# Two rows of a conditioned transformer block: the first row's quantising on ScalarE, the second row's gated unit earlier, and score matmuls of both rows mixed over TensorE's row groups

## Chip, cores and metric

The kernel runs on the 8 cores of one Trainium2 chip. Each core does two of the 16 batch entries ("rows" 0 and 1 below, each 128 positions by 128 features) and nothing is exchanged between cores. The metric is the time of one execution in microseconds of the slowest core.

## What is computed

Four stages follow each other, each conditioned on a small vector per batch entry:

```python
# L0: RMS norm scaled by cond, gated unit, activations quantised to 8 bits, ternary down weights
scale = cond @ norm_w.T + 1.0
h = x * (scale[:, None, :] * rsqrt(mean(x * x) + 1e-6))
val, gate = split(h @ up_w.T, 2)                 # 512 each
h = val * gelu(gate)
y = act_quant(h) @ weight_quant(down_w).T        # scale = 127 / max|h| per position
x = y + x
# L1: adaptive attention (16 heads of 8) and MLP (4 x 128)
g1, b1, g2, b2, a1, a2 = split(silu(t + c_embd) @ W_c.T + b_c, 6)
h = layernorm(x) * g1 + b1
o = softmax(q @ k.T / sqrt(8)) @ v
x = x + (o @ W_o.T + b_o) * a1
x = x + (gelu_tanh((layernorm(x) * g2 + b2) @ W_f1.T + b_f1) @ W_f2.T + b_f2) * a2
# L2: layernorm, a tanh bias;  L3: adapter whose weights depend on the batch entry
out = layernorm(x) * weight + bias + tanh(cond @ lin_w.T + lin_b)
x = x + relu(x @ (Wd + dWd).T + bd) @ (Wu + dWu).T + bu
```

## The kernel before

Every engine has one program, written out by hand, with semaphores between them. What stands where in these programs is the order of the work; no scheduler touches it. Positions lie on partitions for norms and statistics, features on partitions for products. Each of the two rows has four PSUM banks, BA to BD (`pb[0]`, `pb[1]`).

`up(b, j)` multiplies row b with the gate (j=1) or value (j=0) half of up_w. ScalarE's `gelu(b)` and VectorE's `hidden(b)` make the product, `largest`, `step` and `quantise` scale it and round it by adding 1536 in 16-bit floats, `turned_hidden(b)` transposes it (`hqT`) and `ternary_down(b)` multiplies it with the ternary weights. `first_residual`, `stats`, `moments` (VectorE), `root` (GpSimd) and `normed` (VectorE) make the normalised `xn`, `turned_norm` transposes it, ScalarE scales it to `h1T`.

The 16 heads are laid out as four strips j of 32 features, four heads c in each, so that a score matmul uses one strip: 32 rows of TensorE's array, called a row group here. `keys(b)` makes a masked copy `kTm` per head. `plain_scores(b, js)` gives, per strip, the scores of four heads (512 columns) with queries on partitions; `maxima(b, j)` takes the maximum of each query from them. The parts of the maxima (`mparts`) are transposed (`turned_maxima`, `maxT`). `turned_scores(b, js, cs)` gives the same scores with keys on partitions, 128 columns per head, and `less_maxima(b, half)` subtracts the maxima by a further product with a selection matrix. `exps(b, half)` is the exponential of two strips on ScalarE.
The per-entry adapter weights come from `adapter(n, steps)`, four steps of four matmuls on column groups for each of two matrices, which are placed between other matmuls. `gates(b)` and GpSimd's `gate_rows(b)` make a1 and a2 and the biases. `busy(n)` is a filler without a use of its result, as are the `WARM` matmuls at the start.

The stretch of TensorE's program that makes the scores stands in lines 549 to 573, VectorE's from first_residual(0) to its last maximum in lines 906 to 947.

Of the kernel before, what the change touches and what calls it, by code (L numbers as in the profile page):

```python
# [46 lines left out]
WARM = 6  # L47
# [19 lines left out]
def build_program(nc, t_in, out):  # L67
    ctx = ExitStack()
    with ctx:
# [133 lines left out]

        def turns_bank(n):

            return bank(1 - n, BD, S * D)
# [31 lines left out]
        def _(pool):  # L238
# [37 lines left out]
            def gate_rows(b):  # L276
# [6 lines left out]
                pool.wait_ge(s["arow_ready"], turn + 1)  # L283
# [56 lines left out]
        def _(pe):  # L340
# [32 lines left out]
            for n, c0 in enumerate((S_T1, S_LIN)):  # L373
# [3 lines left out]
            up(1, 1)  # L377

            pe.wait_ge(s["dsum_ready"], 1)
            pe.matmul(bank(1, BC, 1), ones[:, :], wmean[:, WM_SUM:WM_SUM + 1], start=True, stop=True  # L380
                      ).then_inc(s["dtot_done"], 1)

# [16 lines left out]
            def gates(b):  # L399

                pe.wait_ge(s[("cvec_ready", "wmean_ready")[b]], (1, 3)[b])
                pe.matmul(bank(1, (BD, BC)[b], 2 * D), z2[:, 3, b:b + 1].broadcast_to([P, P]), wb[:, W_C + 4 * D:W_C + 6 * D],
                          start=True, stop=True).then_inc(s["arow_done"], 1)
# [121 lines left out]
            def adapter_up(b):  # L525
# [3 lines left out]
            pe.wait_ge(s["ld_rows"], 16)  # L529
            pe.matmul(bank(0, BD, 4 * D), ident[:, 0:1].broadcast_to([P, P]), rows[:, R_BA:R_BA + 4 * D],  # L530
                      start=True, stop=True).then_inc(s["spread_done"], 1)
            turned_hidden(0)
            busy(1, 0, BA)
# [4 lines left out]
            busy(2, 0, BA)  # L538
# [32 lines left out]
            plain_scores(1, range(1, NJ))  # L571
            turned_scores(0, range(JH, NJ))
# [47 lines left out]
        def _(act):  # L620
# [39 lines left out]
            turned_hidden(0)  # L660
# [81 lines left out]
        def _(dve):  # L742
# [59 lines left out]
            hidden(0)  # L802
            largest(0)
            step(0)
            quantise(0)

            dve.wait_ge(s["dtot_done"], 1)
            total = bank(1, BC, 1)
# [218 lines left out]
```

## Time and profile before

| | |
|---|---|
| median of 2 runs | 52.5 us (52.44 to 52.55) |
| profiled execution | 51.92 us |
| its span, slowest core | 49.9 us (cores: 49.0 to 49.9) |
| TensorE matmul busy | 42.5 us, 85% |
| VectorE, ScalarE, GpSimd busy | 26.6, 21.8, 18.7 us |
| granted TensorE clock | 1.000 on seven cores, 0.997 on one |

The span runs from the first to the last instruction of a core; some 2.0 us of the execution lie around it. Busy shares are means over all stages, and say little here: the stages have different limits.

### The profile page before, as it was taken

The numbers are of one execution on the slowest core, as the hardware profiler recorded it, in microseconds if no ns is written. First come the engines' busy times: TensorE is split into PE (matmuls) and PEld (weight loads), VectorE is DVE, ScalarE is ACT, GpSimd is POOL, SyncE is SP. The second block draws the span as 40 slices with busy tenths as digits, with TensorE's granted clock in tenths as the row PEclk, the third lists the DMA queues.
The fourth block names the chain that finished last, engine by engine and source line by source line (L and its number), as shares of the span: only waits on it lengthen the run. The fifth ranks groups of instructions, "written<-read, shape, count | busy, mean of one in ns | idle before, by whom it ended". The sixth has DMA issues, their size and how long they took to land.

```text
span 49.9 us, 1192 instructions; the slowest of 8 cores (49.0 to 49.9 us)
## 1 busy us (share of the span) xinstructions
PE 42.5 (85%) x453; PEld 26.4 (53%) x453; DVE 26.6 (53%) x82; ACT 21.8 (44%) x49; POOL 18.7 (37%) x44
## 2 busy tenths in 40 slices
PE   3998806999799889898899999999999999996900
PEld 1334202645365643455664978869649559752800
DVE  2926000699888898698545891185934133240220
ACT  0194054357691562213344380699135529353200
POOL 3206880030150499734699008941204004072000
PEclk9999999999999999999999999999999999999999
DMA  0497699999989999999850000000000000300011
GB/s 0 124 221 47 204 319 299 301 335 269 309 309 288 358 352 328 348 309 299 268 187 9 0 0 13 0 0 0 13 0 0 0 7 0 97 9 0 0 52 53
DMA packets 2791, 7.14 MB, mean 143 GB/s; under 512 B 449, under 2 KB 1505, under 8 KB 2274
## 3 DMA queue, kind: packets, MB, share of 16 engines
q1 hardware_dynamic: 2496, 6.93, 48.5%
q10 hardware_dynamic: 290, 0.14, 1.3%
q8 instruction: 3, 0.05, 0.4%
q14 instruction: 2, 0.02, 0.1%
HBM read 6.68 MB, written 0.13 MB: 137 GB/s over the span
## 4 chain that ended last, share of the span: by engine, by line
PE 45%; DMA 12%; DVE 11%; POOL 10%; ACT 7%; issue 6%; SPq 2%; POOLq 0%; DVEq 0%
DMA wup<-valT_dram 12%; PE banks L462 5%; PE banks L414 5%; PE banks L500 4%; PE banks L483 4%; ACT probs L692 4%; PE banks L366 4%; PE banks L511 4%; POOL a_row L281 3%; PE banks L421 3%; POOL rstd L273 2%; PE banks L448 2%; ACT h1T L670 2%; POOL bias_o L284 2%; DVE xn L837 2%
## 5 line engine op out<-in xcount | busy, mean ns | idle before, releaser
L273 POOL TENSOR_TENSOR rstd<-mv,neghalf 128x1 f32<-128x1 f32 x6 | 3.3, 554 | 10.8 <-DVE mv L833 10.8
L366 PE MATMUL banks<-wup,hT 128*128 128x512 f32 x8 | 4.4, 631 | 2.0 <-DMA wup<-valT_dram 1.8
L857 DVE TENSOR_REDUCE nmax<-banks 128x4 f32<-128x512 f32 x8 | 5.2, 680 | 1.6 <-PE banks L448 1.6
L692 ACT ACTIVATE probs<-banks 128x1024 f32<-128x1024 f32 x4 | 4.0, 1023 | 3.9 <-PE banks L470 3.9
L462 PE MATMUL banks<-qT,kTm 32*128 32x128 f32 x64 | 4.2, 292 | 0.1
L462 PEld LDWEIGHTS banks<-qT,kTm 32*128 32x128 f32 x64 | 3.2, 185 | 1.6 <-issue 0.9
L773 DVE SCALAR_TENSOR_TENSOR hid<-banks,rinv,gate 128x512 f32<-128x512 f32 x2 | 1.5, 748 | 4.3 <-PE banks L366 4.3
L448 PE MATMUL banks<-kTm,qT 32*128 32x512 f32 x16 | 3.3, 630 | 0.2 <-DVE kTm L851 0.2
L828 DVE BATCH_NORM_STATS2 st<-banks 128x6 f32<-128x128 f32 x4 | 1.2, 300 | 4.3 <-PE banks L511 3.0
L349 PE MATMUL banks<-const-bfloat16-1.0 128*128 128x512 bf16 x6 | 2.7, 623 | 0.8 <-PEq L1019 0.8
L366 PEld LDWEIGHTS banks<-wup,hT 128*128 128x128 f32 x8 | 1.2, 189 | 3.2 <-issue 2.6
L344 PE MATMUL banks<-sel,identb 128*128 128x512 bf16 x9 | 2.7, 379 | 0.0
L483 PE MATMUL banks<-probs,ones_pad 128*32 128x128 f32 x64 | 2.6, 279 | 0.1
L879 DVE RECIPROCAL rden<-banks 128x128 f32<-128x128 f32 x2 | 1.9, 958 | 1.3 <-PE banks L483 1.3
L698 ACT ACTIVATE g2T<-banks,cpk 128x128 f32<-128x128 f32 x8 | 2.3, 369 | 0.8 <-PE banks L500 0.8
L837 DVE TENSOR_SCALAR xn<-banks,mv,rstd 128x128 f32<-128x128 f32 x4 | 1.5, 385 | 2.0 <-POOL rstd L273 2.0
L414 PE MATMUL banks<-wdu,hl 128*32 128x256 f32 x32 | 2.6, 391 | 0.0
L262 POOL TENSOR_SCALAR z<-z 128x2 f32<-128x2 f32 x2 | 0.4, 191 | 5.7 <-ACT z L655 2.9
L300 POOL TENSOR_TENSOR wf_s<-wc,a_row 128x512 f32<-128x512 f32 x2 | 2.5, 1261 | 0.0
L636 ACT ACTIVATE gate<-banks,rinv 128x512 f32<-128x512 f32 x2 | 1.4, 687 | 2.4 <-PE banks L366 2.4
L500 PEld LDWEIGHTS banks<-h2T,wc 128*128 128x128 f32 x16 | 1.9, 191 | 0.8 <-ACT h2T L670 0.4
L281 POOL TENSOR_TENSOR a_row<-a_raw,rowb 128x256 f32<-128x256 f32 x2 | 1.6, 809 | 1.9 <-ACT a_raw L713 1.9
(142 smaller groups left out, 96.1 us busy)
## 6 DMA issues: line engine op xcount, KB each, us to landing
wdd<-wdd_dram SPq DMA_DIRECT2D x2, 1024.0 KB, 12.0
wdu<-wdu_dram SPq DMA_DIRECT2D x2, 1024.0 KB, 16.4
wb<-wb_dram SPq DMA_DIRECT2D x1, 576.0 KB, 7.5
wc<-wc_dram SPq DMA_DIRECT2D x1, 576.0 KB, 12.5
wup<-gateT_dram SPq DMA_DIRECT2D x1, 256.0 KB, 3.7
wup<-valT_dram SPq DMA_DIRECT2D x1, 256.0 KB, 6.2
wdown<-downT_dram SPq DMA_DIRECT2D x1, 256.0 KB, 6.0
wa<-wa_dram SPq DMA_DIRECT2D x1, 256.0 KB, 18.8
```

The lines of the kernel that those rows point to most:

```text
L273: pool.tensor_tensor(rstd[:, n, b:b + 1], mv[:, n, b, 1:2], neghalf[:, 0:1], ALU.pow).then_inc(s[f"rstd{k}_ready"], 1)
L281: pool.tensor_tensor(a_row[:, b].rearrange("p a d -> p (a d)"), a_raw[:, b, :], row(R_BA, 2 * D), ALU.add).then_inc(s["arow_ready"], 1)
L344: pe.matmul(bank(b, i, NC * P), identb[:, :], sel[:, :, :].rearrange("p c k -> p (c k)"), start=True, stop=True)
L349: pe.matmul(bank(0, BD, NC * P), one[:, 0:P], one, start=True, stop=True)
L366: pe.matmul(bank(b, j, FF), hT[:, b, :], wup[:, j * FF:(j + 1) * FF], start=True, stop=True).then_inc(s["u_done"], 1)
L414: mm = pe.matmul(dst[j * STRIP:(j + 1) * STRIP, :], hl[:, o:o + STRIP], w[:, i, j, :], start=(i == 0), stop=(i == GI - 1))
L448: pe.matmul(bank(b, j, NC * P), qT[strip(j), b, :], kTm[strip(j), b].rearrange("p c k -> p (c k)"), start=True, stop=True).then_inc(s["s_d ...
L462: pe.matmul(bank(b, j, P, c * P), kTm[strip(j), b, c, :], qT[strip(j), b, :], start=(c == 0), stop=False)
L483: mm = pe.matmul(pb[b][c * STRIP:(c + 1) * STRIP, (BA, BB)[den], 0:P], w, probs[:, b, slot, c * P:(c + 1) * P], start=(slot == 0), stop=(s ...
L500: pe.matmul(hidden_bank(b, c), wc[:, W_F1 + c * D:W_F1 + (c + 1) * D], h2T[:, b, :], start=True, stop=True).then_inc(s["f1_done"], 1)
L692: act.activation(probs[:, b, js, :], pb[b][:, js, :], ACT.Exp, scale=SM_SCALE).then_inc(s["probs_ready"], 1)
L857: dve.tensor_reduce(nmax[:, b, j], pb[b][:, j, :].rearrange("p (c k) -> p c k", k=P), AX_X, ALU.max, negate=True).then_inc(s["max_ready"], 1)
```

## The change

The first row's quantising (`hq`) moves from VectorE to ScalarE, and the second row's gelu goes behind the first row's `hqT` copy there. The spread of four bias rows is split in two. On VectorE the second row's `hidden`, `largest`, `step` and quantising go ahead of the first row's `keys`. On TensorE the second row's `turned_hidden` and `ternary_down` go ahead of the adapter steps, the first row's turned scores all go behind the second row's keys, and are mixed with the second row's plain scores, which are made in the order of strips 2, 3, 0, 1. Three fillers go and one warm matmul is added. In the last part the second row's denominators go ahead of the first row's attention_out, and the adapter steps are grouped anew. GpSimd's steps are reordered to match.

```diff
-WARM = 6
+WARM = 7
@@ gpsimd
             root(0, 0)
             gate_rows(1)
+            gate_biases(1)
+            root(0, 1)
+            pool.wait_ge(s["xn1_ready"], 2)
             gate_rows(0)
+            pool.wait_ge(s["mparts_ready"], 1)
+            gate_biases(0)
             residual_bias(0)
-            root(0, 1)
             residual_bias(1)
-            pool.wait_ge(s["mparts_ready"], 1)
             scaled_out(0)
             scaled_out(1)
             scaled_mlp(0)
+            pool.wait_ge(s["mparts_ready"], 2)
             scaled_mlp(1)
-            pool.wait_ge(s["mparts_ready"], 2)
@@ tensor
+            spread(0)
+            turned_hidden(0)
+            spread(1)
             ternary_down(0)
             up(1, 0)
...
+            turned_norm(0, 0, BC, "xn1_ready", "xn1T_done")
             gates(1)
-            turned_norm(0, 0, BC, "xn1_ready", "xn1T_done")
-            gates(0)
             keys_in(0)
             queries_in(0)
             values_in(0)
+            turned_hidden(1)
             plain_scores(0, range(NJ))
-            pe.wait_ge(s["araw_ready"], S)
-            turned_hidden(1)
+            ternary_down(1)
+            gates(0)
+            pe.wait_ge(s["araw_ready"], 1)
             pe.wait_ge(s["hl_ready"], 2)
-            adapter(0, range(0, 1))
-            ternary_down(1)
-            adapter(0, range(1, GI))
-            turned_scores(0, range(0, JH), range(0, 2))
+            adapter(0, range(0, 3))
             turned_norm(0, 1, BC, "xn1_ready", "xn1T_done")
-            turned_scores(0, range(0, JH), range(2, 3))
+            adapter(0, range(3, GI))
             keys_in(1)
             queries_in(1)
+            values_in(1)
             turned_maxima(0)
-            values_in(1)
+            pe.wait_ge(s["araw_ready"], S)
+            turned_scores(0, range(0, JH), range(0, 2))
+            plain_scores(1, range(2, 3))
+            turned_scores(0, range(0, JH), range(2, 3))
+            plain_scores(1, range(3, NJ))
             turned_scores(0, range(0, JH), range(3, NC))
+            less_maxima(0, 0)
+            turned_scores(0, range(JH, NJ), range(0, 1))
             plain_scores(1, range(0, 1))
-            less_maxima(0, 0)
-            plain_scores(1, range(1, NJ))
-            turned_scores(0, range(JH, NJ))
+            turned_scores(0, range(JH, NJ), range(1, 2))
+            plain_scores(1, range(1, 2))
+            turned_scores(0, range(JH, NJ), range(2, NC))
             less_maxima(0, 1)
@@
             attention_residual(0)
+            values(1, 1, 1, "den_done")
             attention_out(0)
-            values(1, 1, 1, "den_done")
             values(1, 0, 0, "pv_part")
             values(1, 1, 0, "pv_done")
             attention_residual(1)
+            attention_out(1)
             adapter(1, range(0, 1))
             turned_norm(1, 0, BB, "xn2_ready", "xn2T_done")
-            attention_out(1)
             adapter(1, range(1, 2))
             mlp_in(0)
+            turned_norm(1, 1, BB, "xn2_ready", "xn2T_done")
             mlp_residual(0)
-            adapter(1, range(2, 3))
-            turned_norm(1, 1, BB, "xn2_ready", "xn2T_done")
+            adapter(1, range(2, GI))
             mlp_out(0)
-            adapter(1, range(3, GI))
@@ scalar
+            act.wait_ge(s["qs_ready"], 1)
+            act.activation(hq[:, 0, :], hid[:, 0, :], ACT.Copy, bias=ROUND16, scale=qs[:, 0:1]
+                           ).then_inc(s["hq_ready"], 1)
+            turned_hidden(0)
             gelu(1)
-            act.wait_ge(s["spread_done"], 1)
-            act.copy(rowb[:, :], bank(0, BD, 4 * D)).then_inc(s["rowb_ready"], 1)
-            turned_hidden(0)
             act.wait_ge(s["z2_ready"], 1)
             act.activation(z2[:, 1, :], z2[:, 0, :], ACT.Tanh, scale=0.5).then_inc(s["th2_ready"], 1)
+            act.wait_ge(s["spread_done"], 2)
+            act.copy(rowb[:, :], bank(0, BD, 4 * D)).then_inc(s["rowb_ready"], 1)
@@ vector, last part
             inverse_sums(0)
             attended(0)
+            inverse_sums(1)
             second_stats(0)
-            inverse_sums(1)
+            attended(1)
             normed(1, bank(0, BC), 0)
-            attended(1)
```

VectorE, from behind the first row's moments to the second row's residual (x1 from banks1); before:

```order
L914 TENSOR_SCALAR hl<-cpk 32x2 x4
L920 TENSOR_TENSOR cvec<-banks1,cpk 128x8
L837 TENSOR_SCALAR xn<-x1,mv,rstd 128x128
L773 SCALAR_TENSOR_TENSOR hid<-banks1,rinv,gate 128x512
L779 TENSOR_REDUCE amax<-hid 128x1
L851 SCALAR_TENSOR_TENSOR kTm<-banks0,cpk,mask 128x512
L785 TENSOR_SCALAR s127<-amax 128x1
L790 RECIPROCAL qs<-s127 128x1
L792 TENSOR_SCALAR hq<-hid,qs 128x512
L799 TENSOR_SCALAR osc<-s127,wmean 128x1
L857 TENSOR_REDUCE nmax<-banks0 128x4 x2
L843 SCALAR_TENSOR_TENSOR x1<-banks1,osc,x 128x128
```

The same stretch now:

```order
L791 SCALAR_TENSOR_TENSOR hid<-banks1,rinv,gate 128x512
L852 TENSOR_SCALAR xn<-x1,mv,rstd 128x128
L930 TENSOR_TENSOR cvec<-banks1,cpk 128x8
L797 TENSOR_REDUCE amax<-hid 128x1
L803 TENSOR_SCALAR s127<-amax 128x1
L808 RECIPROCAL qs<-s127 128x1
L936 TENSOR_SCALAR hq<-hid,qs 128x512
L866 SCALAR_TENSOR_TENSOR kTm<-banks0,cpk,mask 128x512
L814 TENSOR_SCALAR osc<-s127,wmean 128x1
L943 TENSOR_SCALAR hl<-cpk 32x2 x4
L873 TENSOR_REDUCE nmax<-banks0 128x4
L858 SCALAR_TENSOR_TENSOR x1<-banks1,osc,x 128x128
```

The second row's hid, amax and hq now all stand ahead of the first row's keys (kTm), hl behind them, and one maximum instead of two ahead of the second residual.

TensorE, from the transposed maxima of the first row (mparts) to its last turned scores; maxT,sel subtracts the maxima, kTm,qT are plain scores, qT,kTm turned ones, banks0 the first row and banks1 the second. Before:

```order
L454 MATMUL banks0<-identb,mparts 128x128
L434 MATMUL banks1<-wb,h1T 128x128
L435 MATMUL banks1<-rows,ident 128x128
L462 MATMUL banks0<-qT,kTm 128x128 x2
L448 MATMUL banks1<-kTm,qT 128x512
L470 MATMUL banks0<-maxT,sel 128x128 x8
L448 MATMUL banks1<-kTm,qT 128x512 x3
L462 MATMUL banks0<-qT,kTm 128x128 x8
L470 MATMUL banks0<-maxT,sel 128x128 x8
```

Now:

```order
L463 MATMUL banks0<-identb,mparts 128x128
L471 MATMUL banks0<-qT,kTm 128x128 x4
L457 MATMUL banks1<-kTm,qT 128x512
L471 MATMUL banks0<-qT,kTm 128x128 x2
L457 MATMUL banks1<-kTm,qT 128x512
L471 MATMUL banks0<-qT,kTm 128x128 x2
L479 MATMUL banks0<-maxT,sel 128x128 x8
L471 MATMUL banks0<-qT,kTm 128x128 x2
L457 MATMUL banks1<-kTm,qT 128x512
L471 MATMUL banks0<-qT,kTm 128x128 x2
L457 MATMUL banks1<-kTm,qT 128x512
L471 MATMUL banks0<-qT,kTm 128x128 x4
```

Three plain scores of the second row stood together; now each of the four stands alone between turned scores of the first row that use other row groups.

## Rows read from the trace of the kernel before

**Rows 1.** The page's granted clock in 40 slices (tenths), and TensorE's timeline.

```profile
PEclk9999999999999999999999999999999999999999
0.76 2.72 PE L349 MATMUL banks<-const-bfloat16-1.0 128*128 128x512 bf16 x6 [0.76 <-PEq L1019]
...
7.93 1.10 PE L366 MATMUL banks<-wup,hT 128*128 128x512 f32 x2 [1.84 <-DMA wup<-valT_dram]
```

**Rows 2.** Chain that ended last: start us, length us, what.

```profile
22.60 0.48 DVE xn L837
...
28.74 1.03 ACT probs L692
...
29.82 0.73 PE banks L462 x16
...
31.61 1.03 ACT probs L692
```

**Rows 3.** Timelines of TensorE, VectorE and ScalarE: start, length, instruction [idle before <-releaser].

```profile
13.02 0.40 PE L395 MATMUL banks<-down,hqT 128*128 128x128 f16 x4 [0.26 <-DVE down L816]
...
11.04 0.48 DVE L792 TENSOR_SCALAR hq<-hid,qs 128x512 f16<-128x512 f32 x1
...
8.14 0.63 ACT L647 ACTIVATE down_abs<-wdown 128x512 f32<-128x512 f32 x1 [1.26 <-DMA wdown<-downT_dram]
...
10.71 0.69 ACT L636 ACTIVATE gate<-banks,rinv 128x512 f32<-128x512 f32 x1 [0.55 <-PE banks L366]
...
12.21 0.60 ACT L641 ACTIVATE hqT<-banks 128x512 f16<-128x512 f16 x1
...
13.47 1.28 ACT L664 ACT_TABLE_LOAD   x1
```

**Rows 4.** The chain, then timelines of VectorE and TensorE, 13 to 25 us.

```profile
13.41 0.91 PE banks L366 x2
...
17.22 0.75 DVE L851 SCALAR_TENSOR_TENSOR kTm<-banks,cpk,mask 128x512 f32<-128x512 f32 x1 [0.21 <-PE banks L426]
...
18.27 0.61 DVE L792 TENSOR_SCALAR hq<-hid,qs 128x512 f16<-128x512 f32 x1
...
19.18 1.29 DVE L857 TENSOR_REDUCE nmax<-banks 128x4 f32<-128x512 f32 x2 [0.19 <-PE banks L448]
20.84 0.35 DVE L843 SCALAR_TENSOR_TENSOR x<-banks,osc,x 128x128 f32<-128x128 f32 x1 [0.37 <-PE banks L395]
...
24.66 0.75 DVE L851 SCALAR_TENSOR_TENSOR kTm<-banks,cpk,mask 128x512 f32<-128x512 f32 x1 [0.57 <-PE banks L426]
...
20.42 0.38 PE L395 MATMUL banks<-down,hqT 128*128 128x128 f16 x4 [0.21 <-ACT hqT L641]
```

**Rows 5.** The score stretch: TensorE's timeline, VectorE's, and the chain.

```profile
25.59 0.59 PE L448 MATMUL banks<-kTm,qT 32*128 32x512 f32 x1
25.60 0.28 PE L470 MATMUL banks<-maxT,sel 32*128 32x128 bf16 x2
26.02 0.59 PE L448 MATMUL banks<-kTm,qT 32*128 32x512 f32 x1
...
26.64 0.69 DVE L857 TENSOR_REDUCE nmax<-banks 128x4 f32<-128x512 f32 x1 [1.11 <-PE banks L448]
27.63 1.89 DVE L857 TENSOR_REDUCE nmax<-banks 128x4 f32<-128x512 f32 x3 [0.30 <-PE banks L448]
...
27.59 0.89 PE banks L462 x16
```

**Rows 6.** Timelines of TensorE and VectorE, 33 us to the second MLP output.

```profile
33.99 0.64 PE L483 MATMUL banks<-probs,ones_pad 128*32 128x128 f32 x16
...
42.30 1.06 PE L511 MATMUL banks<-wf_s,g2T 128*128 128x128 f32 x8
...
34.71 0.96 DVE L879 RECIPROCAL rden<-banks 128x128 f32<-128x128 f32 x1
35.58 0.31 DVE L837 TENSOR_SCALAR xn<-banks,mv,rstd 128x128 f32<-128x128 f32 x1
```

More of the change, by code:

```diff
@@ L202, in maxima_bank, with gate_bank @@
             return pb[0][:, BC, :].bitcast(BF16)[:, 0:P]
+        def gate_bank(b):
+            return bank(1, (BB, BD)[b], 2 * D)
         def turns_bank(n):
@@ L282, in gate_rows, with gate_biases @@
                                    row(R_BA, 2 * D), ALU.add).then_inc(s["arow_ready"], 1)
-                pool.wait_ge(s["arow_ready"], turn + 1)
+            def gate_biases(b):
+                pool.wait_ge(s["arow_ready"], S - b)
                 pool.tensor_tensor(bias_o[:, b, :], row(R_BO), a_row[:, b, 0, :], ALU.mult).then_inc(s["bias_ready"], 1)
@@ L376, in _ @@
             mm.then_inc(s["vec1_done"], 1)
-            up(1, 1)
+            pe.wait_ge(s["hT_ready"], 2)
             pe.wait_ge(s["dsum_ready"], 1)
@@ L381, in _ @@
                       ).then_inc(s["dtot_done"], 1)
+            up(1, 1)
             def turned_hidden(b):
@@ L399, in gates @@
             def gates(b):
-                pe.wait_ge(s[("cvec_ready", "wmean_ready")[b]], (1, 3)[b])
-                pe.matmul(bank(1, (BD, BC)[b], 2 * D), z2[:, 3, b:b + 1].broadcast_to([P, P]), wb[:, W_C + 4 * D:W_C + 6 * D],
+                pe.wait_ge(s["cvec_ready"], 1)
+                pe.matmul(gate_bank(b), z2[:, 3, b:b + 1].broadcast_to([P, P]), wb[:, W_C + 4 * D:W_C + 6 * D],
                           start=True, stop=True).then_inc(s["arow_done"], 1)
@@ L527, in adapter_up, with spread @@
                 pe.matmul(bank(b, BA), dT[:, b, :], w_sum[:, 1, b, :], start=False, stop=True).then_inc(s["up_done"], 1)
-            pe.wait_ge(s["ld_rows"], 16)
-            pe.matmul(bank(0, BD, 4 * D), ident[:, 0:1].broadcast_to([P, P]), rows[:, R_BA:R_BA + 4 * D],
-                      start=True, stop=True).then_inc(s["spread_done"], 1)
-            turned_hidden(0)
-            busy(1, 0, BA)
+            def spread(n):
+                pe.wait_ge(s["ld_rows"], 16)
+                pe.matmul(bank(0, BD, 2 * D, 2 * D * n), ident[:, 0:1].broadcast_to([P, P]),
+                          rows[:, R_BA + 2 * D * n:R_BA + 2 * D * (n + 1)], start=True, stop=True
+                          ).then_inc(s["spread_done"], 1)
             pe.wait_ge(s["ld_wt2"], 16)
@@ L537, in _ @@
             pe.matmul(cb[:, 0:S], wt2[:, :], z1[:, 3, :], start=True, stop=True).then_inc(s["vec2_done"], 1)
-            busy(2, 0, BA)
+            spread(0)
+            turned_hidden(0)
+            spread(1)
             ternary_down(0)
@@ L712, in gates @@
                 act.wait_ge(s["arow_done"], S - b)
-                act.copy(a_raw[:, b, :], bank(1, (BD, BC)[b], 2 * D)).then_inc(s["araw_ready"], 1)
+                act.copy(a_raw[:, b, :], gate_bank(b)).then_inc(s["araw_ready"], 1)
             normed(0, G1, BC, "xn1T_done", h1T, "h1T_ready")
@@ L718, in _ @@
             placed_values(0)
+            turned_hidden(1)
             gates(0)
-            turned_hidden(1)
+            normed(1, G1, BC, "xn1T_done", h1T, "h1T_ready")
             adapter_turns(0)
-            normed(1, G1, BC, "xn1T_done", h1T, "h1T_ready")
             queries(1)
@@ L786, in step, with inverse_step @@
                                   ).then_inc(s["s127_ready"], 1)
-            def quantise(b):
+            def inverse_step(b):
                 dve.wait_ge(s["s127_ready"], b + 1)
                 dve.reciprocal(qs[:, b:b + 1], s127[:, b:b + 1]).then_inc(s["qs_ready"], 1)
-                dve.wait_ge(s["qs_ready"], b + 1)
-                dve.tensor_scalar(hq[:, b, :], hid[:, b, :], qs[:, b:b + 1], ROUND16, ALU.mult, ALU.add
-                                  ).then_inc(s["hq_ready"], 1)
             def out_step(b):
@@ L804, in _ @@
             step(0)
-            quantise(0)
+            inverse_step(0)
             dve.wait_ge(s["dtot_done"], 1)
@@ L855, in maxima @@
             def maxima(b, j):
-                dve.wait_ge(s["s_done"], NJ * b + j + 1)
+                dve.wait_ge(s["s_done"], NJ * b + (j + JH * b) % NJ + 1)
                 dve.tensor_reduce(nmax[:, b, j], pb[b][:, j, :].rearrange("p (c k) -> p c k", k=P),
@@ L909, in _ @@
             moments(0, 0)
+            hidden(1)
+            normed(0, x1[:, 0, :], 0)
+            dve.wait_ge(s["cvec_done"], 1)
+            dve.tensor_tensor(cvec[:, :, :], cb[:, 0:4 * S].rearrange("p (n b) -> p n b", b=S),
+                              vec(V_BC, 4).unsqueeze(2).broadcast_to([P, 4, S]), ALU.add).then_inc(s["cvec_ready"], 1)
+            largest(1)
+            step(1)
+            inverse_step(1)
+            dve.wait_ge(s["qs_ready"], 2)
+            dve.tensor_scalar(hq[:, 1, :], hid[:, 1, :], qs[:, 1:2], ROUND16, ALU.mult, ALU.add
+                              ).then_inc(s["hq_ready"], 1)
+            keys(0)
+            out_step(1)
             dve.wait_ge(s["ld_cpk"], 16)
@@ L917, in _ @@
                     h.then_inc(s["hl_ready"], 1)
-            dve.wait_ge(s["cvec_done"], 1)
-            dve.tensor_tensor(cvec[:, :, :], cb[:, 0:4 * S].rearrange("p (n b) -> p n b", b=S),
-                              vec(V_BC, 4).unsqueeze(2).broadcast_to([P, 4, S]), ALU.add).then_inc(s["cvec_ready"], 1)
-            normed(0, x1[:, 0, :], 0)
-            hidden(1)
-            largest(1)
-            keys(0)
-            step(1)
-            quantise(1)
-            out_step(1)
             maxima(0, 0)
-            maxima(0, 1)
             first_residual(1)
@@ L938, in _ @@
             moments(0, 1)
+            maxima(0, 1)
+            normed(0, x1[:, 1, :], 1)
             maxima(0, 2)
-            normed(0, x1[:, 1, :], 1)
             maxima(0, 3)
@@ L945, in _ @@
             maxima_turned(0)
-            for j in range(NJ):
+            for j in (2, 3, 0, 1):
                 maxima(1, j)
```

1 line of the change is left out of this document (removed).

## The prediction

> **What bounds the kernel now.** I read the chain that ended last first, then the timelines of the engines from 8 us on, where each instruction's time and the wait ahead of it stand. Up to 7.9 us the core waits for a weight transfer: the first matmul with valT has 1.84 us of idle time ahead of it [rows 1]. From there TensorE works almost without a gap, but what it works on is set by a few handovers: the second row's normalised input leaves VectorE at 22.60, the second half of the first row's exponentials starts at 28.74, and only behind those can the second row's turned scores start, at 29.82 [rows 2]. So a gain has to bring that 29.82 forward, and has to survive the stretch from there to the second row's MLP output, whose matmuls start at 42.30 [rows 6]. Everything behind 42.30 is untouched.
>
> **Start-up.** One more warm matmul: six take 2.72 us [rows 1], so one costs 0.45 us on TensorE. It lies ahead of the 1.84 us wait for valT, which hides it. Cost 0; without that cover 0.45 us.
>
> **First row quantised on ScalarE.** VectorE loses a 0.48 us instruction. ScalarE's nearest row is down_abs, 512 elements from SBUF, 0.63 us [rows 3]. The path becomes: scale ready 11.04, quantise 0.63, handover to TensorE about 0.15 (my estimate; the wait ahead of the 20.42 matmuls, a handover from ScalarE, is 0.21 [rows 4]), transposes 0.40 (as the four ternary matmuls, of the same shape), hqT copy 0.60, handover 0.15: 12.97, where the ternary matmuls start at 13.02 now. VectorE had been what they waited for (0.26 us, the row says), so the 0.48 us that leave VectorE turn into 0.05: ScalarE's path is next. Bounds: 0.15 earlier if the quantising takes no longer than hqT, 0.15 later if it takes gate's 0.69 and both handovers 0.21.
>
> The second row's gate (0.69) now stands behind hqT, so it ends at 13.5. Then come the tanh of z2, which was done by 13.47, the start of the table load, and is now 0.3 later (the condition vectors with it by some 0.2), rowb, and the load, 1.28 us [rows 3]: ScalarE is free at about 15.8, when the first row's transposed norm arrives. No slack there: whatever ScalarE takes longer is paid once by h1T, but see the next step. Splitting the spread matmul and dropping three fillers adds and frees TensorE time that is idle anyway: 0.
>
> **Second row's GLU forward on VectorE.** hid of the second row can start when its value matmul ends, 13.41 + 0.91 = 14.32: 0.75, as kTm, an instruction of the same form. Then come (shorter ones estimated) norm 0.3, cvec 0.15, absolute maximum 0.65, as a maximum of 512, two tiny steps 0.35, quantise 0.61 [rows 4], and gaps of 0.04: the first row's keys can start on VectorE at 17.4, or 17.2 where the second quantising takes 0.48 as the first did. They start at 17.22 now. So the forward move costs the first row nothing or 0.2 us; I take 0.05. Its profit is elsewhere: the second row's ternary matmuls no longer stand behind the adapter at 20.42 but right behind the first row's plain scores, at about 19.25. They stop being what the second residual waits for. What is late next is the first maximum on VectorE, which ends at 19.83 (two take 1.29 from 19.18 [rows 4]): the residual starts at 19.9 instead of 20.84, a gain of 0.94. The steps from there to the second norm are the same, so the norm goes from 22.60 to 21.7. Behind it stand two maxima and the two parts of the maxima, where there was one maximum: 0.45 + 2 x 0.66 + 0.4 = 2.2, so the second row's keys are made from 23.87 instead of 24.66, **0.8 us** earlier. This is a VectorE without a gap from 19.3 to 24.8.
>
> **The mix.** Now one plain-score matmul, 512 columns in two passes on one row group, starts at 25.59, its second pass at 26.02, and a maximum of it can start at 26.64, 1.05 us after the first pass. Sixteen turned passes on two groups take 0.89 [rows 5]. From 25.59 on the subtracting matmuls of another group run from 25.60, beside the first plain pass and ahead of the second, so groups do work beside each other and one group's queue does not hold up the others at once. With that, the first half is turned scores from 24.2 (0.89), subtracting 0.2, and beside them plain scores of groups 2 and 3 from 24.68: done at 25.5. The second half is as long, behind the plain pass on its groups: done at 26.6. Exponentials run 25.6 to 26.62 and 26.62 to 27.65, where the second starts at 28.74 now: 2.1 us earlier. But the second row's turned scores also need its four maxima: the first from 24.68 + 1.05 = 25.73, then four at 0.63 (three take 1.89 [rows 5]) to 28.25, and 0.06 to hand over. So 29.82 becomes **28.3**, a gain of 1.5. VectorE is the one that is late there; ScalarE would have allowed 27.8.
>
> The Trainium skill (TensorE: Matmul & The Clock Gate, Part 3, What overlaps and what doesn't) speaks against this: matmuls start and end in program order and are never reordered. The rows here differ, since subtracting matmuls start between the two passes of a plain one that stands ahead of them. By the rule the mix would give the second rival below.
>
> **The tail.** From here I count in today's times. The second row's last denominators now stand ahead of the first row's attention_out. They need the last exponentials, which start one length behind 31.61 and end about 33.6, so they start at 33.7, where they start at 33.99 behind attention_out now. Sixteen passes show 0.64, of which some 0.18 is the end of the last; so attention_out follows at 34.25, some 0.65 later than now. On VectorE the second reciprocal (0.96) goes ahead of the first row's statistics, so the first row's norm moves from 35.58 to 36.45 [rows 6]. TensorE fills this with work it has to do anyway (values, the x1b product, one adapter step), but waits about 0.1 for the second row's attended values and 0.15 for h2T. Two adapter steps now side by side save one change of tile shape; a norm behind mlp_in costs as much. The second row's MLP output starts at 42.5 instead of 42.30: **0.2 us lost**. Bounds: 0, if the filling is complete, and 0.87, the whole delay of the norm.
>
> **GpSimd's** moves: the second row's root comes ahead of the first row's gate row and biases, which end well before 30 us, and are wanted at 31.7. scaled_mlp(1) and the base weights stand behind the second row's maxima parts, as base did, 1.3 us earlier than now; root(1, 0) is queued behind them and would be delayed one for one if they ran late. Cost 0.
>
> **Sum:** -1.5 + 0.2 = -1.3 us. The profiled execution took 51.92, of which 49.9 is span and 2.0 lies around it: it would become 48.6 + 2.0 = 50.6. The median before is 52.5, 0.6 above the profiled execution; on its scale the forecast is **51.2 us**, 2.5% less. A measurement of this kernel can tell about 2% from no change, that is 1.05 us: below 51.45 counts as faster, above 53.55 as slower.
>
> **Rivals.** (a) The tail gives back more. Both rows now reach the output projection together, and if the norm's 0.87 us stays open beside TensorE, 0.65 of the gain goes: 51.85. For it: the first row's chain (reciprocal, statistics, root, norm) has no slack once the second reciprocal stands in it. Against: TensorE has over 2 us of its own work between. The same result comes if the second row's keys gain only 0.2.
>
> (b) Groups don't overtake. A plain score's second pass then holds all that follows for 0.43 us (25.59 to 26.02). Per half two such holds, 0.86 in place of being hidden: the halves end at 26.3 and 28.1, the exponentials at 29.1, the second row's turned scores at 29.25, a gain of 0.55, less the tail's 0.2: 52.15, no measurable change. This is the skill's rule as a mechanism; against it stand the rows just read.
>
> (d) More: the tail loses nothing and the maxima come sooner: 50.8.
>
> **How the numbers follow.** Forecast (50.9 to 51.45) 0.48; (d) 0.10; (a), which spans up to 52.0, 0.22; (b) or a mix that yields nothing, 52.0 to 52.6, 0.14; (c) 0.06. Faster by over 2%: forecast and (d), and nothing of the others: 0.57. Within 2%: (a), (b): 0.37. Slower 0.06. The range reaches from (d)'s lower side, 50.5, to within (b), 52.3, and leaves out (c) and half of (b) and some of (d), under 2 in 10.
>
> **What would show it.** ScalarE's quantise at 11.05 and 0.6 long; ternary matmuls at 13.0; the first keys on VectorE at 17.2 to 17.4; the second residual at 19.9; the second norm at 21.7; second keys at 23.9; plain scores beside turned ones, their passes 0.43 apart with turned passes between; the first exponentials at 25.6, the second at 26.6; the second row's turned scores at 28.3 behind a maximum, not an exponential; the last MLP output at 41.0. Wrong if plain passes start only in program order, if the granted clock drops, if the second residual waits for something other than the maximum, or if TensorE waits over 0.5 us between 34 and 38.

## The result, and the profile after

| | before | after |
|---|---|---|
| median | 52.1 us of 10 runs | 50.7 us of 11 runs |
| compared (medians of the runs kept) | 52.06 us | 50.30 us, ratio 0.966 [0.960, 0.972] |
| profiled execution | 51.92 us | 49.94 us |
| spans of the cores | 49.0 to 49.9 us | 47.2 to 47.9 us |

The change is faster by 3.4%. In some executions the cores of a die take longer, mostly at a lower granted clock, and these (six of the eleven of after and five of the seven of the experiment second_row_late among them) are left out of what is compared. The forecast was 51.2 us, the range 50.5 to 52.3: the sign is right, and the time lies 0.2 us below the range.

The page of after, its busy times and the granted clock in 40 slices. TensorE's busy time fell by 0.7 us, the span by 2.0; the clock stays full until the last slice.

```profile
PE 41.8 (87%) x453; PEld 26.9 (56%) x453; DVE 26.2 (55%) x81; ACT 22.4 (47%) x50; POOL 18.6 (39%) x44
PEclk9999999999999999999999999999999999999996
```

The timelines of after's slowest core up to the second row's keys (start, us, engine, line, what; in brackets idle time ahead and who ended it). They answer to [rows 1], [rows 3] and [rows 4]: valT at 7.48, ScalarE's quantise, the ternary matmuls, then VectorE.

```profile
7.48 1.10 PE L375 MATMUL banks<-wup,hT 128*128 128x512 f32 x2 [0.29 <-DMA wup<-valT_dram]
8.69 0.75 DVE L791 SCALAR_TENSOR_TENSOR hid<-banks,rinv,gate 128x512 f32<-128x512 f32 x1 [3.15 <-PE banks L375]
10.58 0.72 ACT L673 ACTIVATE hq<-hid,qs 128x512 f16<-128x512 f32 x1 [0.87 <-DVE qs L808]
12.54 0.38 PE L404 MATMUL banks<-down,hqT 128*128 128x128 f16 x4 [0.29 <-ACT hqT L657]
16.03 0.49 DVE L936 TENSOR_SCALAR hq<-hid,qs 128x512 f16<-128x512 f32 x1
16.54 0.75 DVE L866 SCALAR_TENSOR_TENSOR kTm<-banks,cpk,mask 128x512 f32<-128x512 f32 x1
18.50 0.69 DVE L873 TENSOR_REDUCE nmax<-banks 128x4 f32<-128x512 f32 x1
19.23 0.35 DVE L858 SCALAR_TENSOR_TENSOR x<-banks,osc,x 128x128 f32<-128x128 f32 x1
19.82 0.20 DVE L951 TENSOR_SCALAR w<-cpk 128x1 f32<-128x1 f32 x1
19.93 0.28 DVE L953 TENSOR_SCALAR c<-tanb,cpk 128x2 f32<-128x2 f32 x1
20.98 0.35 DVE L852 TENSOR_SCALAR xn<-x,mv,rstd 128x128 f32<-128x128 f32 x1
22.92 0.75 DVE L866 SCALAR_TENSOR_TENSOR kTm<-banks,cpk,mask 128x512 f32<-128x512 f32 x1
```

The mixed scores, which answer to [rows 5]: L471 are turned scores, L457 plain ones, L479 the subtraction of the maxima.

```profile
23.73 0.69 PE L457 MATMUL banks<-kTm,qT 32*128 32x512 f32 x1
23.80 0.39 PE L471 MATMUL banks<-qT,kTm 32*128 32x128 f32 x4
23.99 0.66 PE L457 MATMUL banks<-kTm,qT 32*128 32x512 f32 x1
24.02 0.50 PE L471 MATMUL banks<-qT,kTm 32*128 32x128 f32 x6
24.26 0.59 PE L457 MATMUL banks<-kTm,qT 32*128 32x512 f32 x1
...
24.49 0.59 PE L457 MATMUL banks<-kTm,qT 32*128 32x512 f32 x1
24.52 0.33 PE L479 MATMUL banks<-maxT,sel 32*128 32x128 bf16 x6
```

And what follows from them on VectorE, ScalarE and TensorE, to the second row's MLP output, as in [rows 2] and [rows 6].

```profile
24.89 2.48 DVE L873 TENSOR_REDUCE nmax<-banks 128x4 f32<-128x512 f32 x4 [1.08 <-PE banks L457]
25.24 2.03 ACT L710 ACTIVATE probs<-banks 128x1024 f32<-128x1024 f32 x2 [1.40 <-PE banks L479]
27.52 0.73 PE L471 MATMUL banks<-qT,kTm 32*128 32x128 f32 x16
32.09 0.96 DVE L895 RECIPROCAL rden<-banks 128x128 f32<-128x128 f32 x1 [0.87 <-PE banks L492]
34.11 0.41 DVE L852 TENSOR_SCALAR xn<-banks,mv,rstd 128x128 f32<-128x128 f32 x1 [0.23 <-POOL rstd L277]
40.34 1.06 PE L520 MATMUL banks<-wf_s,g2T 128*128 128x128 f32 x8
```

The start-up differs between executions, so I count from the start of the first row's `hid` on VectorE. This table has, for each kernel of the study, the start of each event less that of `hid`, as the median of the eight cores of its profiled execution; end is the end of the span. The kernels are told of below; after_again is after once more.

| | keys 0 | residual 1 | norm 1 | keys 1 | exps a | exps b | turned 1 | MLP out 1 | end |
|---|---|---|---|---|---|---|---|---|---|
| before | 8.08 | 11.71 | 13.46 | 15.52 | 17.73 | 19.60 | 20.68 | 33.16 | 40.74 |
| after | 7.85 | 10.54 | 12.29 | 14.23 | 16.55 | 17.55 | 18.88 | 31.70 | 39.30 |
| before_warm7 | 8.09 | 11.71 | 13.47 | 15.53 | 17.74 | 19.61 | 20.69 | 33.17 | 40.77 |
| after_warm6 | 7.85 | 10.54 | 12.29 | 14.23 | 16.55 | 17.55 | 18.83 | 31.76 | 39.35 |
| hq0_on_vector | 7.90 | 10.58 | 12.34 | 14.28 | 16.60 | 17.60 | 18.99 | 31.81 | 39.41 |
| unmixed | 7.85 | 10.53 | 12.29 | 14.23 | 16.20 | 18.07 | 19.58 | 32.39 | 39.97 |
| tail_before | 7.85 | 10.54 | 12.29 | 14.23 | 16.55 | 17.55 | 18.93 | 31.42 | 38.99 |
| second_row_late | 8.15 | 11.99 | 13.75 | 15.69 | 18.01 | 19.01 | 20.28 | 33.10 | 40.68 |
| same_groups | 7.85 | 10.53 | 12.29 | 14.23 | 17.16 | 19.12 | 20.20 | 33.02 | 40.62 |
| plain3_behind_less | 7.85 | 10.53 | 12.29 | 14.22 | 16.35 | 18.07 | 19.15 | 31.96 | 39.55 |
| plain3_early | 7.85 | 10.54 | 12.29 | 14.22 | 16.52 | 17.48 | 18.82 | 31.64 | 39.23 |
| c2_later | 7.85 | 10.54 | 12.11 | 14.05 | 16.37 | 17.37 | 18.64 | 31.47 | 39.04 |
| best | 7.85 | 10.54 | 12.11 | 14.05 | 16.34 | 17.31 | 18.64 | 31.26 | 38.86 |
| after_again | 7.85 | 10.54 | 12.29 | 14.23 | 16.55 | 17.55 | 18.94 | 31.75 | 39.34 |

Behind `hid` after gains 1.44 us, of 1.80 gained at the second row's turned scores. The two profiled executions differ by 1.98; 0.5 more is `hid` itself, at 8.76 before and 8.26 after in the median core. What that is, the first experiments ask.

### The profile page after: what moved, and what is told of

The parts are those of the page before. It is cut to its first block, busy times and chain, and to the rows that moved or that the text cites. A ratio compares the mean times of both kernels' runs of the same rounds, so it can differ in the third digit from the quotient of the medians.

```text
span 47.9 us, 1194 instructions; the slowest of 8 cores (47.2 to 47.9 us)
## 1 busy us (share of the span) xinstructions
PE 41.8 (87%) x453; PEld 26.9 (56%) x453; DVE 26.2 (55%) x81; ACT 22.4 (47%) x50; POOL 18.6 (39%) x44
## 4 chain that ended last, share of the span: by engine, by line
PE 41%; DMA 13%; issue 11%; ACT 10%; DVE 8%; POOL 7%; SPq 3%; POOLq 0%; DVEq 0%
DMA wdown<-downT_dram 13%; PE banks L492 7%; PE banks L423 6%; PE banks L471 4%; ACT probs L710 4%; POOL rstd L277 3%; PE banks L430 3%; PE banks L509 2%; PE banks L520 2%; DVE xn L852 2%; PE banks L375 2%; PE banks L504 2%; POOL a_row L285 2%; PE banks L479 2%; DVE hid L791 2%
## 5 line engine op out<-in xcount | busy, mean ns | idle before, releaser
L471 PE MATMUL banks<-qT,kTm 32*128 32x128 f32 x64 | 3.9, 285 | 0.0
L471 PEld LDWEIGHTS banks<-qT,kTm 32*128 32x128 f32 x64 | 3.4, 185 | 0.5 <-ACT probs L710 0.3
L457 PE MATMUL banks<-kTm,qT 32*128 32x512 f32 x16 | 3.6, 635 | 0.0
L430 PE MATMUL banks<-ident,xn 128*128 128x128 f32 x6 | 1.9, 311 | 0.8 <-DVE xn L852 0.7
L492 PE MATMUL banks<-probs,v_pad 128*32 128x128 f32 x64 | 2.3, 274 | 0.0
```

What stands on the lines that cost most here:

```text
L430: pe.transpose(bank(b, i), xn[:, n, b, :], ident[:, :]).then_inc(s[done], 1)
L457: pe.matmul(bank(b, j, NC * P), qT[strip(j), b, :], kTm[strip(j), b].rearrange("p c k -> p (c k)"), start=True, stop=True).then_inc(s["s_d ...
L471: pe.matmul(bank(b, j, P, c * P), kTm[strip(j), b, c, :], qT[strip(j), b, :], start=(c == 0), stop=False)
L492: mm = pe.matmul(pb[b][c * STRIP:(c + 1) * STRIP, (BA, BB)[den], 0:P], w, probs[:, b, slot, c * P:(c + 1) * P], start=(slot == 0), stop=(s ...
```

## The experiments

**One warm matmul, on either kernel.**

```diff
-WARM = 6
+WARM = 7
```

> The kernel before with seven warm matmuls in place of six, and nothing else. The measured gain of the change is some 0.3 us larger than what the trace shows behind the first row's hid. Theory A: the start-up did it, as the warm matmul moves the first value matmul forward; then this kernel gains 0.3 to 0.5 us (ratio 0.990 to 0.994) and the first value matmul starts at 7.0 to 7.1 in the median core, where it starts at 7.54 before. Theory B: the warm matmul is hidden behind the transfer of valT, as predicted, and the transfer lands when it lands; then ratio 1.000 within 0.003, with a start of the value matmul anywhere from 7.0 to 7.9.

Measured: 0.997 [0.993, 1.002] of before.

```diff
-WARM = 7
+WARM = 6
```

> The changed kernel with six warm matmuls as before the change. Theory A (the warm matmul brings time in start-up): 0.3 to 0.5 us slower than the changed kernel, a ratio to before of 0.972 to 0.976. Theory B (nothing but hidden work): the same as the changed kernel, ratio 0.966 within 0.004.

Measured: 0.976 [0.970, 0.982] of before. The ratios don't decide: 0.997 is near what theory B expected, 0.976 is what theory A expected, and the interval of 0.976 overlaps that of after. Behind `hid` neither moved (40.77 against 40.74, 39.35 against 39.30). The first value matmul of the median core started at 7.54 in before, 7.22 with the seventh warm matmul, 7.05 in after and 7.45 without it, but kernels whose start is the same, instruction for instruction, spread from 6.8 to 7.4 over their profiles. The spans settle more: averaged over the compared runs, the median core's span was 1.58 us shorter than before's when after was run once more, and 1.40 is the gain behind `hid` in that profile. Some 0.2 us is left for the start, and the warm matmul isn't shown to give that either.

**The first row's quantising back on VectorE.**

```diff
-            act.activation(hq[:, 0, :], hid[:, 0, :], ACT.Copy, bias=ROUND16, scale=qs[:, 0:1]
+            dve.tensor_scalar(hq[:, 0, :], hid[:, 0, :], qs[:, 0:1], ROUND16, ALU.mult, ALU.add
```

> The changed kernel with the first row's quantising back on VectorE; gelu of the second row stays behind the hqT copy. The prediction's term is 0.05 us: ternary matmuls of the first row then start 3.9 us behind hid, where they start 3.85 behind it with ScalarE; ratio to before 0.966 to 0.968. Rival: with the whole VectorE programme 0.48 us later up to the first row's keys, the keys move from 7.85 to 8.1 us behind hid and all that follows 0.25 us: ratio 0.970 to 0.972.

Measured: 0.972 [0.965, 0.978] of before. In the traces it costs 0.05 us at the keys and 0.1 at the end, not the 0.25 of the rival. So this part of the change is worth some 0.1 us; the ratio can't tell that from nothing.

**Mix undone, the rest kept.**

```diff
-            turned_scores(0, range(0, JH), range(0, 2))
-            plain_scores(1, range(2, 3))
-            turned_scores(0, range(0, JH), range(2, 3))
-            plain_scores(1, range(3, NJ))
-            turned_scores(0, range(0, JH), range(3, NC))
+            turned_scores(0, range(0, JH))
             less_maxima(0, 0)
-            turned_scores(0, range(JH, NJ), range(0, 1))
-            plain_scores(1, range(0, 1))
-            turned_scores(0, range(JH, NJ), range(1, 2))
-            plain_scores(1, range(1, 2))
-            turned_scores(0, range(JH, NJ), range(2, NC))
+            plain_scores(1, (2, 3, 0, 1))
+            turned_scores(0, range(JH, NJ))
```

> The changed kernel with the four plain scores of the second row together, behind the first half's subtraction, instead of mixed between the first row's turned scores. If the mix is what brings the turned scores of the second row forward (0.5 us between keys and turned scores in the trace, 0.7 as predicted): first half's exponentials 0.3 us earlier than in the changed kernel, but maxima 0.9 us and the second half's exponentials 1.0 us later, the second row's turned scores 0.9 us later, ratio to before 0.982 to 0.985. If the groups do not gain by the mix but by the earlier keys alone: no later than 0.2 us, ratio 0.966 to 0.970.

Measured: 0.987 [0.980, 0.994] of before, too wide to say by itself whether it is 2% faster. In the traces the second row's turned scores come 0.70 later than in after, the end 0.67. The first exponentials come 0.35 earlier, the second half 0.52 later. VectorE of its slowest core: the maxima wait 1.83 us for plain scores, not 1.08.

```profile
23.10 0.75 DVE L859 SCALAR_TENSOR_TENSOR kTm<-banks,cpk,mask 128x512 f32<-128x512 f32 x1
...
25.82 2.48 DVE L866 TENSOR_REDUCE nmax<-banks 128x4 f32<-128x512 f32 x4 [1.83 <-PE banks L457]
```

**The last part in before's order**, on TensorE from attention_residual(0) to mlp_out(1) and on VectorE:

```diff
-            values(1, 1, 1, "den_done")
             attention_out(0)
+            values(1, 1, 1, "den_done")
...
-            inverse_sums(1)
...
+            inverse_sums(1)
```

> The changed kernel with the last part (from the first row's x1b product to the last MLP output, on TensorE and VectorE) in the order of before. Prediction: the new order loses 0.2 us (0.3 by the trace of the changed kernel), so this one is 0.2 to 0.35 us faster than the changed kernel, ratio to before 0.960 to 0.963. Rival: the new order costs nothing of its own and the 0.3 us come from work (exponentials, values) that now stands closer: ratio 0.966, the MLP output of the second row 12.8 us behind the second row's turned scores, as in the changed kernel.

Measured: 0.965 [0.961, 0.969] of before; the end comes 0.31 us earlier than in after. From the second row's turned scores to its MLP output it is 12.49 us, as before's 12.48; after takes 12.82. So the rival falls: the new order itself costs this.

**The second row's gated unit late again, the mix kept.**

```diff
-            turned_hidden(1)
             plain_scores(0, range(NJ))
-            ternary_down(1)
+            turned_hidden(1)
...
-            adapter(0, range(0, 3))
+            adapter(0, range(0, 1))
+            ternary_down(1)
+            adapter(0, range(1, 3))
```

and VectorE's order of before up to the first row's maxima.

> The changed kernel without the forward move of the second row's gated unit: VectorE in the order of before from the first row's moments to its parts of the maxima, and the second row's transposes and ternary matmuls behind the first row's plain scores and the first adapter step. The mix stays. If the forward move is worth what the trace shows (second row's keys 1.3 us earlier than before, of which 0.9 by the residual): second residual 0.9 to 1.2 us later, keys 0.8 to 1.3 us later, ratio to before 0.982 to 0.990. Rival: the turned scores that left the stretch ahead of the keys would give the gain by themselves; then ratio 0.970 or less.

Measured: 1.011 [1.004, 1.018] of before, from two runs only, where 0.982 to 0.990 was expected. That ratio says little: in each of the two a core or two was granted only 0.96 of the clock. Their median core's span was 49.05 us, where before had 48.97. In the profiled execution one core was granted 0.929 and the other seven 0.994 or more, so the median core is read here: 40.68 behind `hid`, before 40.74. The second residual came 1.45 later than in after and the keys 1.46, more than the expected 0.9 to 1.2 and 0.8 to 1.3. The mix without the forward move brings the turned scores forward by 0.40 against before, and the new last part takes 0.34 of that back. That 0.40 is a little low for the mix by itself, since the keys here come 0.17 later than in before.

**Both plain scores of a half on the row groups of the turned ones.**

```diff
-            plain_scores(1, range(2, 3))
+            plain_scores(1, range(0, 1))
```

and so on: strips 0, 1 in the first half, 2, 3 in the second.

> The changed kernel with the same mix in order but the plain scores of the second row on the same row groups as the turned scores around them (strips 0 and 1 in the first half, 2 and 3 in the second). If groups work beside each other and only within one group in order: each half becomes 0.9 us longer, first exponentials 0.6 to 0.9 us later, turned scores of the second row 0.8 to 1.3 us later, ratio to before 0.982 to 0.992. If the array takes matmuls strictly in the order of the program whatever their group, it makes no difference which group they use: ratio 0.966 within 0.004.

Measured: 0.997 [0.993, 1.001] of before, worse than the 0.982 to 0.992 expected. The turned scores come 1.32 us later than in after, and the whole gain of the mix is gone and more: 0.6 us worse than no mix at all. The maxima now wait twice:

```profile
25.34 1.29 DVE L873 TENSOR_REDUCE nmax<-banks 128x4 f32<-128x512 f32 x2 [1.27 <-PE banks L457]
27.08 1.29 DVE L873 TENSOR_REDUCE nmax<-banks 128x4 f32<-128x512 f32 x2 [0.46 <-PE banks L457]
```

**The fourth strip's plain score behind the subtraction**, since the exponentials of after start 0.38 us after the subtraction's matmuls end.

```diff
-            plain_scores(1, range(3, NJ))
...
             less_maxima(0, 0)
+            plain_scores(1, range(3, NJ))
```

> The changed kernel with the second plain score (strip 3) of the second row moved behind the first half's subtraction. In the changed kernel the last subtracting matmul of that half ends by 24.86 but the exponentials start at 25.24. Theory: the end of a matmul is told in program order, so the subtraction waits for the plain score ahead of it in the program although that one is on another group; then the exponentials here start 0.1 us behind the last subtracting matmul, 0.3 us earlier. Rival: that gap is the semaphore's or ScalarE's and stays. The time hardly changes by either, since the maxima are then late by the same: ratio 0.964 to 0.969.

Measured: 0.974 [0.969, 0.979] of before. ScalarE of its slowest core:

```profile
25.03 1.02 ACT L709 ACTIVATE probs<-banks 128x1024 f32<-128x1024 f32 x1 [1.20 <-PE banks L479]
26.75 1.02 ACT L709 ACTIVATE probs<-banks 128x1024 f32<-128x1024 f32 x1 [0.70 <-PE banks L479]
```

The first exponentials start 0.20 earlier, the second 0.52 later, since the strip's matmul now runs in the second half: 0.25 us worse in all. Behind the last subtracting matmul they start 0.19 us later, not the 0.1 expected; in after it was 0.39. So one half of that gap hangs on the plain score ahead, and the other half stayed.

**After once more, and three versions of it.**

> The changed kernel once more, on another chip and against fresh runs of the kernel before. Between the start of the first row's hid and the end everything took 39.30 us in the median core, and that should come again within 0.1. Theory B (the part of the gain ahead of hid is the scatter of the transfer): the first value matmul starts anywhere from 6.9 to 7.6 in the median core, and the ratio is nearer to 0.972, which 1.44 of 52.05 us gives, than 0.966: 0.968 to 0.975. Theory A (start-up gains 0.3 to 0.5 by the change): again 0.962 to 0.968.

Measured: 0.971 [0.967, 0.975], 50.01 us, all events within 0.06 of the first profile. That is what theory B expected, though the interval reaches into theory A's range.

```diff
             turned_scores(0, range(0, JH), range(0, 2))
-            plain_scores(1, range(2, 3))
-            turned_scores(0, range(0, JH), range(2, 3))
-            plain_scores(1, range(3, NJ))
-            turned_scores(0, range(0, JH), range(3, NC))
+            plain_scores(1, range(2, NJ))
+            turned_scores(0, range(0, JH), range(2, NC))
```

> The changed kernel with both plain scores of the first half (strips 2 and 3) ahead of the turned scores of heads 2 and 3, instead of one of them behind head 2. If the end of the subtraction is told only when the plain score ahead of it in the program has ended: first exponentials 0.15 to 0.3 us earlier than 16.55 us behind hid, second ones too, the second row's turned scores at most 0.1 us earlier since they then wait for the maxima. Rival: order among groups plays no part: 16.55 stays. Time within 0.1 us of the changed kernel either way.

Measured: 0.971 [0.967, 0.974]. The strip's matmul moved by only 0.09 us, the exponentials by 0.03: the expected 0.15 to 0.3 didn't come, and the run tells little about the cause.

```diff
-            dve.tensor_scalar(w2[:, :], vec(V_L2W), vec(V_L2W), None, ALU.mult).then_inc(s["w2_ready"], 1)
-            dve.tensor_scalar(c2[:, 0, :], tanb[:, :], vec(V_L2B), vec(V_L2W), ALU.add, ALU.mult
...
+            dve.tensor_scalar(w2[:, :], vec(V_L2W), vec(V_L2W), None, ALU.mult).then_inc(s["w2_ready"], 1)
+            dve.tensor_scalar(c2[:, 0, :], tanb[:, :], vec(V_L2B), vec(V_L2W), ALU.add, ALU.mult
```

> The changed kernel with two small VectorE instructions of the last stage (w2 and the first part of c2), which stand between the second row's statistics and moments, moved ahead of the second row's maxima, where VectorE waits 1.08 us. If VectorE is what bounds from the first maximum to the second row's keys, as the trace shows (no gap from 18.5 to 23.6), all behind comes 0.25 to 0.3 us earlier: second norm 12.0 behind hid instead of 12.29, end 39.0 instead of 39.30. Rival: TensorE or GpSimd bound there: under 0.1 us.

Measured: 0.964 [0.960, 0.969]. The two small instructions, at 19.82 and 19.93 in after, went from between the second row's statistics and moments to just ahead of its maxima: the norm comes 0.18 earlier, the end 0.30 (against after_again; 0.26 against after). Ahead of the maxima VectorE waits anyway.

The last one takes tail_before, c2_later and plain3_early together.

> The changed kernel with three edits: the last part in the order of before, w2 and c2 behind the second row's keys, and both plain scores of the first half early. The single effects add if they lie on one path: 0.31 (measured) + 0.25 to 0.3 + 0 to 0.1, so 38.6 to 38.8 us from the first row's hid to the end, against 39.30 changed and 40.74 before, and a ratio to before of 0.955 to 0.962. If the earlier second row only meets a later wait in the last part, 38.9 to 39.0.

Measured: **0.960 [0.955, 0.965]**, 49.70 us, the lowest of all, though the intervals of c2_later and tail_before overlap it. Behind `hid` it takes 38.86, 0.48 us less than after_again. The gains don't quite add: 38.6 to 38.8 was the sum. VectorE of its slowest core:

```profile
18.81 0.35 DVE L857 SCALAR_TENSOR_TENSOR x<-banks,osc,x 128x128 f32<-128x128 f32 x1
...
22.33 0.75 DVE L865 SCALAR_TENSOR_TENSOR kTm<-banks,cpk,mask 128x512 f32<-128x512 f32 x1
24.29 2.48 DVE L872 TENSOR_REDUCE nmax<-banks 128x4 f32<-128x512 f32 x4 [0.76 <-PE banks L457]
```

What VectorE still waits for is the plain scores, 0.76 us, which follow from its own keys.

## Why the prediction was right in sign and short in size

**The step that failed** is the last one: "The median before is 52.5, 0.6 above the profiled execution; on its scale the forecast is 51.2". The two runs shown were on the high side: ten gave 52.1, and the three sets beside the experiments 52.4, 51.6 and 51.7. On the scale of 52.06 the same gain of 1.3 gives 50.76, and the range becomes 50.06 to 51.86, with the measured 50.30 inside it. That is 0.44 of the 0.9 us between forecast and result. The other part is the sum itself, -1.5 + 0.2: its first term was too small, as the second row's keys came 1.29 earlier and not 0.8, and the turned scores 1.80 and not 1.5; the tail took more than forecast, 0.34. Together that is 1.44 behind `hid` instead of 1.3, so the sum came out nearly right because its errors partly cancel. The measured difference of 1.76 [1.45, 2.07] is larger still; the second measurement of the same kernel gave 1.5 [1.3, 1.7], so no further cause is taken from it.

**Start-up**: right, 0 behind `hid`. But the cover of 1.84 us [rows 1] was that of one core in one execution: in after it was 0.29, and on one core of tail_before the gate's and the value's matmuls stood in a row, with no wait for valT at all:

```profile
6.11 2.11 PE L375 MATMUL banks<-wup,hT 128*128 128x512 f32 x4
```

There a warm matmul more has no cover left. Its price on such a core was not measured.

**First row's quantise**: the ternary matmuls were to come 0.05 earlier and came 0.03 (3.88 to 3.85 behind `hid`). ScalarE took 0.72 for it, a little over the upper bound of 0.69; the first handover, 0.07 in the chain (11.30 to 11.37), was shorter than my 0.15.

**The gated unit forward**: keys(0) was forecast at +0.05 and came at -0.23. The second quantise took 0.49, not 0.61 (why it took 0.61 in [rows 4] isn't shown), and independent instructions overlapped: the norm starts 0.08 before `hid` has ended, where the forecast put 0.04 between them. That carries on: residual -1.17 (forecast -0.94), norm -1.17 (-0.9). From norm to keys it took 1.94 instead of 2.2, so keys(1) is -1.29, not **-0.8**. This is the largest error of the sum. The named next wait was right: the first maximum ends at 19.19, the residual starts at 19.23.

**The mix** was to give 0.7 from the keys to the turned scores and gives 0.51, so -1.80 stands against -1.5. From the second keys to the maxima it took 1.97 us (22.92 to 24.89) instead of 1.86, and the handover behind the maxima 0.15 instead of 0.06. The forecast left ScalarE half a microsecond spare; VectorE and ScalarE end within 0.1 us of each other, 27.37 and 27.27, because the first exponentials came 2.32 behind the keys and not 1.73. unmixed, same_groups and second_row_late together show that neither part does it alone: the forward move without the mix gives 1.10 at the turned scores, the mix without the move 0.40, both 1.80, and only with different row groups in each half.

**The tail** was +0.2 and is +0.34 (12.48 to 12.82). Rival (a) in small: the first row's norm comes 6.59 after the second row's turned scores (34.11 less 27.52), where it was 5.76, 0.83 later (forecast 0.87), and TensorE's own work covers a little less of it than I took.

**The rivals.** (b) falls as I put it: plain passes don't hold the row groups that follow. The trace shows it at 23.99 and 24.26, and same_groups shows the price if they share a group. Completion is another matter, and a part of it stays open; the ends of matmuls in these profiles are modelled, not observed. After's subtraction ends at 24.86, the last plain score placed ahead of it at 25.08, and only at 25.24 do the exponentials start, 0.39 behind the subtraction. With that plain score placed behind it (plain3_behind_less) they start 0.19 behind it, and with none ahead (unmixed) 0.04:

```profile
24.70 0.33 PE L479 MATMUL banks<-maxT,sel 32*128 32x128 bf16 x6
...
25.07 1.02 ACT L703 ACTIVATE probs<-banks 128x1024 f32<-128x1024 f32 x1 [1.05 <-PE banks L479]
```

The clearest case is in the kernel before. There the last subtracting matmul in the program, whose semaphore the exponentials wait for, overtakes three of the other row group: it is the last of the three in the first row below, starts at 26.46 and ends at 26.68. The ones ahead of it in the program end at 26.83, and the exponentials start at 26.87, 0.04 behind those:

```profile
26.03 0.65 PE L470 MATMUL banks<-maxT,sel 32*128 32x128 bf16 x3
26.50 0.21 PE L470 MATMUL banks<-maxT,sel 32*128 32x128 bf16 x1
26.56 0.27 PE L470 MATMUL banks<-maxT,sel 32*128 32x128 bf16 x2
...
26.87 1.02 ACT L692 ACTIVATE probs<-banks 128x1024 f32<-128x1024 f32 x1 [1.19 <-PE banks L470]
```

So it seems that a matmul can be done and not yet be reported while one ahead of it runs. The Trainium skill (TensorE: Matmul & The Clock Gate, Part 3, What overlaps and what doesn't) says that matmuls start and end in program order. The starts here don't (23.99 ahead of 24.26); the ends, as the waiting engine sees them, fit it. A further 0.16 to 0.20 us ahead of the exponentials stays unexplained. It is there in all kernels that mix different groups, plain3_behind_less included, where the only plain score ahead has ended before the subtraction, and neither in unmixed nor in same_groups, where the exponentials follow the subtraction by 0.04. (c) didn't happen: the granted clock is full in every slice of the page but the last, which lies behind the last MLP output.

## What to carry to other kernels

A mix of long and short matmuls over row groups pays if each half's long ones use other groups than its short ones: at the turned scores it gave 0.70 us against no mix, and the same order on the same groups cost 1.32. What waits for the short ones may still wait for long ones placed ahead of them (0.20 us here). Take a change of several edits apart one by one: the two that matter gave 0.40 and 1.10 us without each other and 1.80 together, the quantising some 0.1, and the new last part cost 0.3 us, so undoing it made the kernel faster. And put a forecast on the scale of many runs: the two runs of before stood 0.44 us above what was compared, a quarter of the gain.

## What the runs showed of the hardware

Matmuls of different row groups overtake each other at their start (23.99 ahead of 24.26 in after), while what waits for their completion starts as if it were told in program order (26.87 in before, 0.04 behind the last one ahead), with 0.16 to 0.20 us more in some kernels that is unexplained. The start-up's weight transfer scatters: the first value matmul starts at 6.8 to 7.4 us in the median core with the same code, and at 6.2 to 7.9 on single cores of all the profiles. The same rounding of 128x512 to 16 bits takes 0.72 us on ScalarE and 0.49 on VectorE. And two instructions of 0.2 and 0.28 us between a row's statistics and their moments cost 0.18 us at its norm and 0.26 to 0.30 at the end.
